# Finer pieces and later transposes in the convolution steps, and the last two experts taken by pairs of images

## The diff under test

In all twelve steps chunks 4 and 5 of the image become pieces of one chunk each instead of one piece of two. The group sums for images 1 and 2 stand after the second and the fourth centre of step 0 instead of after the fourth. The sixteen transposes of the first two images for the experts, two before and two after the tiles of each half of steps 6 and 7, now begin after the first tiles of step 6, and four of them stand after the last tiles of step 7; the split of the first expert's W1 on VectorE moves into step 7's first half. For the first half of step 0, and for both halves of step 11, half of the halo transfers are issued by ScalarE's queue beside SyncE's.

The last two experts (6 and 7) run as four parts: expert 6 for images 0 and 1, expert 7 for images 0 and 1, expert 6 for images 2 and 3, expert 7 for images 2 and 3. Each part is a hidden pass and an output pass, and both experts' weights are loaded and split twice. The results of images 0 and 1 are transposed and added beside the third and the fourth part, those of images 2 and 3 around steps 8 and 9. The stores of images 0 to 2 go out by two chunks instead of four.

```diff
+LAST = NE - 2
+ENDING = ((LAST, 0, LAST), (LAST + 1, 0, LAST + 1), (LAST, 1, LAST + 2), (LAST + 1, 1, LAST + 3))
...
+THIRDS_BY_ACT = ((0, 0), (11, 0), (11, 1),)
...
 def pieces(g):
 
     if g == 0:
-        return [(0, 1), (1, 1), (2, 2), (4, 2), (6, 2)]
-    return [(i, 2) for i in range(0, NCH, 2)]
+        return [(0, 1), (1, 1), (2, 2), (4, 1), (5, 1), (6, 2)]
+    return [(0, 2), (2, 2), (4, 1), (5, 1), (6, 2)]
...
-for _g in range(8, 12):
-    for _i in range(0, NCH, QUAD):
-        _y = [("y", 3, _i + _k) for _k in range(QUAD)] if _g == 8 else []
-        ORDER += _y[:2] + [("c", _g, _i + _k) for _k in range(QUAD)] + _y[2:]
+ORDER += [("c", 8, i) for i in range(QUAD)] + [("y", 3, 0), ("y", 3, 1)]
+ORDER += [("c", 8, i) for i in range(QUAD, NCH)] + [("y", 3, i) for i in range(2, NCH)]
+ORDER += [("c", g, i) for g in range(9, 12) for i in range(NCH)]
 X_NEW_AT = {k: n + 1 for n, k in enumerate(ORDER)}
 
 
 
-PREPARED_AT = 6
+
+PREPARED = {(6, 0, 1): (0, 1), (6, QUAD, 0): (2, 3), (6, QUAD, 1): (4, 5),
+            (7, 0, 0): (6, 7), (7, 0, 1): (8, 9), (7, QUAD, 0): (10, 11),
+            (7, QUAD, 1): (12, 13, 14, 15)}
...
+    def neighbours(t0, t1):
+
+        return ((0, R - 1, -1, max(t0, 1), t1), (1, 0, 1, t0, min(t1, NT - 1)))
+
+    def halo_columns(queue, s, t0, t1, signal):
+
+        for below, row, by, u0, u1 in neighbours(t0, t1):
+            for half in range(2):
+                shifted_rows(queue, s, half * HALF_P + (BELOW if below else ABOVE),
+                             slice(row, P, R), by, u0, u1 - u0, 0, signal)
+
+    def halo_thirds(queue, s, t0, t1, signal):
+
+        for below, row, by, u0, u1 in neighbours(t0, t1):
+            for half in range(2):
+                w = 1 - half
+                shifted_rows(queue, s, half * HALF_P + THIRD + DEAL * NC * below,
+                             slice(w * HALF_P + row, (w + 1) * HALF_P, R),
+                             by, u0, u1 - u0, -1 if w == 1 else 1, signal)
...
             sp.wait_ge(lo_ok, PIECE_OF[g, QUAD] + 1)
-            halo_part(s, 0, NT // 2, halo_a[s])
+            halo_columns(sp, s, 0, NT // 2, halo_a[s])
+            if (g, 0) not in THIRDS_BY_ACT:
+                halo_thirds(sp, s, 0, NT // 2, halo_a[s])
             sp.wait_ge(lo_ok, PIECE_OF[g, NCH - 1] + 1)
-            halo_part(s, NT // 2, NT, halo_b[s])
+            halo_columns(sp, s, NT // 2, NT, halo_b[s])
...
         def load_w1(e):
             if e > 0:
                 sp.wait_ge(w1_ok, e)
-            sp.dma_start(W1F[:], w1[e]).then_inc(w1_in, 16)
+            sp.dma_start(W1F[:], w1[e if e < NE else e - 2]).then_inc(w1_in, 16)
...
         scale_and_bias(0)
-        low_parts(0, 0, 3)
+        low_parts(0, 0, 4)
         scale_and_bias(1)
-        low_parts(0, 3)
+        low_parts(0, 4)
...
-        for g in range(8):
+        slot_free(0)
+        for k in range(5):
+            normalise_piece(k)
+        act.wait_ge(lo_ok, PIECE_OF[0, QUAD] + 1)
+        halo_thirds(act, 0, 0, NT // 2, halo_a[0])
+        normalise_piece(5)
+        for g in range(1, 8):
             normalise(g)
-        for k in range(NCH):
-            xt_high(k)
-        for k in range(NPR):
-            xt_high(NCH + 2 * k)
-            xt_high(NCH + 2 * k + 1)
-            if k == 2:
+        for m in range(2 * NCH):
+            xt_high(m)
+            if m == NCH + 1:
                 split_high(W1F, W1S, w1_in, w1_hi, 0)
...
-        last_hidden(e)
+
+        def ending_hidden(k):
+
+            e, p, load = ENDING[k]
+            act.wait_ge(g2_mm, 4 * LAST + 2 * k)
+            split_high(W2F, W2S, w2_in, w2_hi, load)
+            for ft in range(FT):
+                a = 16 * LAST + FT * k + ft
+                act.wait_ge(hid_ok, a - 1)
+                gelu(e, ft, a)
+                if p == 1:
+                    act.wait_ge(gelu_ok, a + 1)
+                    act.activation(HID[k % 2][:, 0, ft], SCR[:, ft % 2, 0:CH], ACT.Copy, scale=HS
+                                   ).then_inc(hid_hi, 1)
+            if k + 1 < len(ENDING):
+                act.wait_ge(g1_mm, 16 * LAST + FT * (k + 1))
+                split_high(W1F, W1S, w1_in, w1_hi, load + 1)
+
+        def ending_result(k, dh):
+            e, p, _ = ENDING[k]
+            act.wait_ge(g2_mm, 4 * LAST + 2 * k + dh + 1)
+            act.activation(
+                yt_part(e, p, dh),
+                bank(G2_BANK + dh).rearrange("p (t r) -> p t r", r=R),
+                ACT.Identity, bias=BT[:, e * DH + NE * FT + dh:e * DH + NE * FT + dh + 1],
+                scale=1.0 / (HS * WS)).then_inc(yt_ok, 1)
+
+        for k in range(len(ENDING) - 1):
+            ending_hidden(k)
+            for dh in range(DH):
+                ending_result(k, dh)
+        ending_hidden(3)
         slot_free(8)
         normalise_piece(FIRST_PIECE[8])
-        result(e, 1, 0)
         normalise_piece(FIRST_PIECE[8] + 1)
+        ending_result(3, 0)
         normalise_piece(FIRST_PIECE[8] + 2)
-        result(e, 1, 1)
         normalise_piece(FIRST_PIECE[8] + 3)
-
-        def store_half(b, i):
-            act.wait_ge(x_new, X_NEW_AT["c", 8 + b, i + NCH // 2 - 1])
-            act.dma_start(out[b][:, i * CH:(i + NCH // 2) * CH], x_chunk(b, i, NCH // 2)
-                          ).then_inc(out_done, 16)
...
+
+        def store(b):
+            for i in range(0, NCH, 2):
+                act.wait_ge(x_new, X_NEW_AT["c", 8 + b, i + 1])
+                act.dma_start(out[b][:, i * CH:(i + 2) * CH], x_chunk(b, i, 2)
+                              ).then_inc(out_done, 16)
+
+        def last_thirds(half):
+            s = SLOT[11]
+            act.wait_ge(pads_ok[s], 2)
+            act.wait_ge(zero_ok[s], 4)
+            act.wait_ge(conv_mm, 2 * NCH * (HAD[11] + 1))
+            act.wait_ge(lo_ok, PIECE_OF[11, NCH - 1 if half else QUAD] + 1)
+            halo_thirds(act, s, half * NT // 2, (half + 1) * NT // 2, (halo_a, halo_b)[half][s])
 
         for g in range(9, 11):
             normalise(g)
+        store(0)
...
         slot_free(11)
-        for k in range(NPR):
+        for k in range(4):
             normalise_piece(FIRST_PIECE[11] + k)
-            if k % 2:
-                store_half(0, NPR * (k // 2))
+        last_thirds(0)
+        normalise_piece(FIRST_PIECE[11] + 4)
+        last_thirds(1)
         for b in range(1, NB - 1):
-            for i in range(0, NCH, NCH // 2):
-                store_half(b, i)
+            store(b)
...
-                m = NCH * (g - PREPARED_AT) + i
-                if g >= PREPARED_AT:
+                for m in PREPARED.get((g, i, 0), ()):
                     xt_low(m)
-                    xt_low(m + 1)
                 for k in range(QUAD):
                     conv_update(g, i + k)
                 if i > 0:
                     variance(3 + g)
-                if g >= PREPARED_AT:
-                    xt_low(m + 2)
-                    xt_low(m + 3)
+                for m in PREPARED.get((g, i, 1), ()):
+                    xt_low(m)
                 for k in range(QUAD):
                     conv_stats(g, i + k)
                 if i == 0:
                     deviation(3 + g)
-            if g == 7:
-                split_low(W1F, W1S, w1_in, w1_hi, w1_ok, 0)
+                if (g, i) == (7, 0):
+                    split_low(W1F, W1S, w1_in, w1_hi, w1_ok, 0)
             aggregate(4 + g)
...
+        def in_third(ft):
+            if ft in (4, 7):
+                mlp_chunk(0, (4, 7).index(ft))
+
+        def in_fourth(ft):
+            if ft == 2:
+                mlp_chunk(1, 2)
+                variance(12)
+            if ft in (4, 6):
+                mlp_chunk(1, ft // 2 + 1)
+
+        w2_parts(LAST)
+        ending_hidden(0)
+        w2_parts(LAST + 1)
+        ending_hidden(1)
+        w2_parts(LAST + 2)
+        ending_hidden(2, in_third)
+        for i in range(2, NCH):
+            mlp_chunk(0, i)
         aggregate(12)
+        mlp_chunk(1, 0)
+        mlp_chunk(1, 1)
         deviation(12)
-        mlp_chunk(1, 0)
-        variance(12)
-        for i in range(1, NCH):
+        w2_parts(LAST + 3)
+        ending_hidden(3, in_fourth)
+        for i in range(5, NCH):
             mlp_chunk(1, i)
         aggregate(13)
+        deviation(13)
+        variance(13)
         for i in range(NCH):
             mlp_chunk(2, i)
-            if i == 0:
-                deviation(13)
-            if i == 2:
-                variance(13)
         aggregate(14)
-        deviation(14)
-
-        for g in range(8, 12):
+
+        def last_updates(g, i, n):
+
+            for k in range(QUAD):
+                conv_update(g, i + k)
+                if n is not None and k == 0:
+                    deviation(n)
+                if n is not None and k == 1:
+                    variance(n)
+
+        last_updates(8, 0, 14)
+        mlp_chunk(3, 0)
+        mlp_chunk(3, 1)
+        last_updates(8, QUAD, None)
+        for i in range(2, NCH):
+            mlp_chunk(3, i)
```

(206 more changed lines are left out.)

22 lines of the change are left out of this document (7 added, 15 removed).

## The program it belongs to

```
def _gn(v, G=4, eps=1e-05):
    B_, C_, H_, W_ = v.shape
    g = v.reshape(B_, G, C_ // G, H_, W_)
    m = jnp.mean(g, axis=(2, 3, 4), keepdims=True)
    s = jnp.var(g, axis=(2, 3, 4), keepdims=True)
    return ((g - m) / jnp.sqrt(s + eps)).reshape(v.shape)

x = x + _L0_conv_ref(_gn(x), L0_conv_weight, L0_conv_bias)
x = x + _L1_conv_ref(_gn(x), L1_conv_weight, L1_conv_bias)
x = x + _L2_conv_ref(_gn(x), L2_conv_w1, L2_conv_b1, L2_conv_w2, L2_conv_b2)
x = x + _L3_conv_ref(_gn(x), L3_conv_weight, L3_conv_bias)
# L0, L1, L3: 3x3, stride 1, padding 1, 8 channels to 8, plus a bias
# L2: h = gelu(einsum("bend,edf->benf", x, w1) + b1); einsum("benf,efd->bend", h, w2) + b2
```

## Where the time went without the edit

| What | Number |
| --- | --- |
| median of 3 runs | 595.76 us (594.5 to 597.54) |
| the profiled execution's own time | 597.69 us |
| its span in the profile | 595.9 us |
| TensorE busy (matmul) | 532.5 us, 89% |
| VectorE busy | 366.1 us, 61% |
| ScalarE busy | 273.1 us, 46% |
| GpSimd busy | 160.3 us, 27% |

### Profiler output for the unedited kernel

How to read it: one execution, slowest core, us unless ns; L and a number is a source line. 1 busy time by engine, 2 the same in 40 slices (tenths; PEclk the granted TensorE clock), 3 DMA queues, 4 the chain that set the end, 5 groups by cost and what they waited for, 6 DMA issues and landing times.

```text
span 595.9 us, 9048 instructions
## 1 busy us (share of the span) xinstructions
PE 532.5 (89%) x3326; PEld 260.9 (44%) x3326; DVE 366.1 (61%) x648; ACT 273.1 (46%) x318; POOL 160.3 (27%) x169
## 2 busy tenths in 40 slices
PE   1679999796989999999999999999999988786956
PEld 1335445353544444444444444444444445443422
DVE  4669999599676394292490670851933396867323
ACT  2797788223535453362451551633533364455600
POOL 4597888733360000000000000000000012575600
PEclk9869999799799999999999999999999997768998
DMA  8655555521120121012101101210100000323695
GB/s 331 273 129 137 145 135 147 147 73 71 70 71 1 70 72 71 2 68 70 70 0 70 70 21 49 70 70 0 70 0 1 0 2 1 101 70 92 241 312 172
DMA packets 12725, 53.18 MB, mean 89 GB/s; under 512 B 2956, under 2 KB 3084, under 8 KB 9356
## 3 DMA queue, kind: packets, MB, share of 16 engines
q1 hardware_dynamic: 11532, 45.88, 24.6%
q10 hardware_dynamic: 1164, 6.91, 3.0%
HBM read 25.83 MB, written 8.39 MB: 57 GB/s over the span
## 4 chain that ended last, share of the span: by engine, by line
PE 72%; DVE 14%; POOL 4%; DMA 3%; SPq 3%; ACT 3%; issue 2%; DVEq 0%; POOLq 0%; ACTq 0%
PE PS L915 28%; PE PS L894 26%; PE PS L804 7%; PE PS L797 7%; DVE ST L578 5%; DVE X L617 3%; SPq L248 3%; DVE X L633 3%; DMA X<-x 1%; DMA HALO<-XN 1%; POOL XN L342 1%; PE PS L855 1%; DVE XT L626 1%; ACT SCR L426 1%; PE PS L871 1%
## 5 line engine op out<-in xcount | busy, mean ns | idle before, releaser
L894 PE MATMUL PS<-XT,W1S 128*128 (+1 forms) x768 | 171.7, 382 | 7.0 <-DVE W1S L640 6.8
L915 PE MATMUL PS<-HID,W2S 128*128 128x512 f16 x768 | 172.6, 383 | 1.6 <-DVE W2S L640 1.6
L458 ACT ACTIVATE SCR<-PS,CONST 128x512 f32<-128x512 f32 x128 | 87.2, 687 | 75.0 <-PE PS L894 38.8
L894 PEld LDWEIGHTS PS<-XT,W1S 128*128 128x128 f16 x768 | 75.4, 99 | 96.0 <-issue 9.9
L915 PEld LDWEIGHTS PS<-HID,W2S 128*128 128x128 f16 x768 | 75.8, 99 | 89.1 <-issue 3.5
L342 POOL TENSOR_TENSOR XN<-SCR,XN 128x1024 f16<-128x1024 f32 (+1 forms) x49 | 99.2, 2031 | 23.6 <-ACT SCR L426 23.6
L691 DVE SCALAR_TENSOR_TENSOR HID<-SCR,HID 128x512 f16<-128x512 f32 x128 | 88.5, 691 | 14.1 <-ACT HID L479 10.0
L640 DVE SCALAR_TENSOR_TENSOR W2S<-W2F,W2S 128x2048 f16<-128x2048 f32 x8 | 18.3, 2290 | 118.6 <-ACT W2S L454 118.6
L315 POOL MEMSET HALO<- 48x520 f16 x12 | 6.3, 527 | 311.8 <-PE PS L894 311.3
L578 DVE BATCH_NORM_STATS2 ST<-X 128x6 f32<-128x512 f32 x128 | 81.5, 682 | 9.3 <-DMA X<-x 8.2
L421 ACT ACTIVATE XN<-X,SC 128x1024 f16<-128x1024 f32 (+1 forms) x49 | 59.6, 1215 | 53.9 <-POOL SC L333 53.9
(11 more groups left out here) (44 smaller groups left out, 405.5 us busy)
## 6 DMA issues: line engine op xcount, KB each, us to landing
W1F<-w SPq DMA_DIRECT2D x8, 1024.0 KB, 4.8
W2F<-w SPq DMA_DIRECT2D x8, 1024.0 KB, 4.8
HALO<-XN SPq DMA_DIRECT2D x48, 129.9 KB
out<-X ACTq DMA_DIRECT2D x6, 1024.0 KB, 6.3
HALO<-XN SPq DMA_DIRECT2D x48, 121.8 KB
X<-x SPq DMA_DIRECT2D x2, 2048.0 KB, 19.2
HALO<-XN SPq DMA_DIRECT2D x48, 64.9 KB
HALO<-XN SPq DMA_DIRECT2D x48, 60.9 KB
```

The source lines that it names most:

```text
L458: act.activation(SCR[:, ft % 2, 0:CH], bank(ft % G_RING), ACT.Gelu, bias=BT[:, ds(e * FT + ft, 1)], scale=1.0 / (XS * WS)).then_inc(gelu_o ...
L894: mm = pe.matmul(bank(ft % G_RING), W1S[:, w, h * NF + ft * P:h * NF + (ft + 1) * P], rhs, start=(n == 0), stop=(n == 3 * DH - 1))
L915: mm = pe.matmul(bank(G2_BANK + h), W2S[:, w, ft * NW + h * P:ft * NW + (h + 1) * P], HID[p][:, part, ft], start=(ft == 0 and part == 0 an ...
```

## Forecast, written ahead of the run

TensorE bounds the middle, but not the experts' entry or the ending, where it waits. 1.5 + 4 + 2 + 8 + 5 + 2 = 22.5 us takes 595.76 to about 573 us, 8 in 10 between 564 and 583.

## On the chip

Run time went down by 3.4%.

The changed kernel takes 575.85 us (575.58 to 576.91, 4 runs) against 596.23 us for the kernel before in the same comparison: ratio 0.9663, 95% interval 0.9634 to 0.9692, 20.4 us less. The prediction was 573 us, 564 to 583.

The account below looks back on a forecast made before the run.

Parts of the forecast that it names:

- Start and entry to the experts: Steps 0 to 7: 1.5 us from the start, about 4 of 10.4 us of waiting removed where the experts begin.
- the sooner halo of step 0: Start: halo can leave about 5 us sooner, but the second group sum still waits for loads; 1.5 us counted.
- later transposes and an earlier W1 split: Entry to the experts: remove about 4 of 10.4 us of TensorE waits; the rest, VectorE's own work, stays.
- Parts of the last two experts: Experts 6 and 7: the 3.67 us wait and VectorE's slow pace go, less a stall; 2 us gained.
- a stall of some 3 us in the third part: Experts 6 and 7 in four parts: splitting weights twice costs some 3 us in the third part.
- the feared stall of 5 us in each part: Way to the other side: second W1 and W2 loads and splits stall four parts 5 us each; 599 us with longer halo transfers.
- Statistics of image 3 some 8 us sooner by not completing image 2 first: Ending: image 2 need not be complete before step 8, so image 3's statistics come some 8 us sooner than 547.51.
- Last halo and smaller pieces, 5 and 2 us: Ending: half the last halo's issues on ScalarE's queue take 5 us off; smaller last pieces give 2 us.
- the 15 us of step 11 behind the halo: End of the kernel: the 15 us of step 11 behind 580.74 were to stay unchanged.
- The 2 us for smaller last pieces: Ending: smaller last pieces bring a little more, 2 us.

## Looking back

### Why the prediction was right, and which of its steps were not

**The main cause of the outcome.** The change whose absence costs most of the 20.4 us is the taking of the last two experts by pairs of images. With the two experts put back alone the kernel took 589.18 us, 13.3 more than the changed kernel's 575.85. With pairs, the results of images 0 and 1 are added while TensorE still has two parts of expert work, and the statistics of image 1 are ready 5 us before the last output product ends; without them they come 2 us after it, and both group sums, each with a trip through VectorE, leave TensorE idle (1.92 and 2.92 us of waiting), and the granted clock falls: its mean from 480 to 530 us is 0.86 instead of 0.97, and the first twelve centre products of step 8 take 5.14 us instead of 2.63. Second are steps 0 to 7: put back alone, 582.34 us, 6.5 more. The order around steps 8 and 9 put back alone gave 580.12 us, 4.3 more, and the last halo with the stores 579.49 us, 3.6 more. The four sum to 27.7 us and not to 20.4, because they are not independent: the new order without the pairs reaches the statistics of image 3 2.8 us later than the old kernel did, counted from the start of expert 6, so the experiment on the pairs counts that loss too. Up to that point pairs and order together save 8.1 us; the pairs alone save 6.9 under the old order and 10.9 under the new one. So the pairs are the largest part by either count, but by the smaller one hardly larger than steps 0 to 7.

**Start and entry to the experts: right.** The prediction said 1.5 us for the sooner halo of step 0 and 4 us for later transposes and an earlier W1 split. The first output update of step 0 starts 6.2 us sooner (42.07 to 35.88), but by the second half of step 5 only 2.5 us are left (104.30 to 101.78), and the first output product of the experts starts 6.4 us sooner (168.69 to 162.30): 2.5 and 3.9 us. TensorE's 6.8 us wait for the low half of W1 went, but 1.7 us of waiting for a transposed chunk came in its place, and the waits in front of the transposes rose from 5.8 to 7.3 us; together 12.8 us became 9.0. The split is that of one pair of executions. In the six executions with the changed steps 0 to 7 the first output product starts between 159.95 and 163.05 us, and in the kernel with these steps put back at 167.12, so the gain is some 4 to 9 us by the trace and 6.5 by the medians.

**Parts of the last two experts: right direction, too small.** The prediction was 2 us for the stretch from expert 6 to the last output product, with a stall of some 3 us in the third part. The stretch went from 97.4 to 93.0 us, 4.4 us, and the stall measures 2.1 us: 0.53 and 1.57 us before two of the result transposes, which waited for chunks that VectorE added between its hidden work (the first) and behind the split of W1 (the second). No split held up a hidden pass, so the feared stall of 5 us in each part did not appear.

**Statistics of image 3 some 8 us sooner by not completing image 2 first: the step that failed.** The prediction counted these 8 us beside the 2 us of the parts. Between the last output product and these statistics the two traces differ by 3.7 us only; 8.1 us is what both stretches gained together. The order put back alone moved the statistics by 1.2 us. VectorE still has sixteen chunks to add and take statistics of, and it is busy for 27.4 of the 34 us from 499 to 533 us, so at most 6.6 us of the stretch are waiting that an order could still remove. What the order does bring is behind them: the variance sum of image 3 stands after one centre instead of after four at the lower clock, and from the statistics to the last update the kernel needed 37.1 us with the old order and 31.2 with the new.

**Last halo and smaller pieces, 5 and 2 us: undersized, and a term was missing behind it.** From the statistics of image 3 to the last update the kernel went from 45.8 to 31.2 us, 14.6 us. What the prediction called the last halo is that of the first half of step 11; 12.7 of the 14.6 us lie before the tiles that wait for it (33.5 us after the statistics in the kernel before, 20.8 now) and 1.9 behind. Halo and stores make most of it: put back together, the stretch took 41.9 us, 10.6 more. The order around steps 8 and 9, put back alone, costs 5.9 us here; the two overlap. The prediction put the gain down to the second queue. The runs show store traffic beside the halo: the change also moves the stores of images 1 and 2 behind ScalarE's share of step 11's halo, where before they went out beside the halo of its first half. With halo and stores put back, the last issues of that halo took 1.6 to 2.2 us each on SyncE's queue and its last transfer 7.9 us; in the changed kernel the median issue of that queue from 538 us on is 0.6 us. That the stores slow the issues shows with nothing else altered: without the stores of images 0 to 2 no halo issue after 530 us took more than 0.80 us, where the changed kernel, beside the stores of image 0, has issues of up to 2.39 us. The prediction also let the 15 us of step 11 behind the halo stay, though its first tiles ran with a granted clock of 0.50 after a wait of 6.6 us; in the changed kernel TensorE waits 0.6 us for halos in all of steps 8 to 11. The 2 us for smaller last pieces stand in no run by themselves. And it took it that time saved at the halo is time saved at the end. It is not: the stores, now behind the halo, run for 11.1 us after the last update instead of 2.8. Without the stores of images 0 to 2 the kernel took 568.50 us, so they cost 7.35 us. With step 11's halo on SyncE's queue alone ScalarE began its stores 6.4 us sooner, the last update came 9 us later, and the kernel took 577.33 us, only 1.5 more.

**The sum.** Forecast: 5.5 + 2 + 8 + 7 = 22.5 us. Measured in the traces: 6.4 + 4.4 + 3.7 + 14.6 - 8.3 = 20.8 us (20.4 by the medians). That the total held is luck: two terms were too small, one was too large, and one of the opposite sign was missing.

The Trainium skill, DMA: Bandwidth & Descriptors, Rules for kernel authors, says that spreading DMAs over several engines does not help bandwidth, as they share the same DMA engines, and only saves issue time. The runs agree in the total alone: one queue or two for the last halo differ by 1.5 us. For the last update they differ by 9 us, but there the second queue also decides when the stores begin. The same page, Specifications, puts the fabric's ceiling at 435 GB/s; the trace shows 400 and 401 GB/s from 560 to 570 us, below it, with the DMA share at 1.04 and 1.02.

What stays open: one queue for the last halo without any stores was not tried, so what the second queue saves by itself is not shown; nor were the smaller pieces of steps 8 to 11 put back alone. Whether stores of image 1 issued between 540 and 555 us, where DMA moved 71 to 162 GB/s, would shorten the end without slowing the halo was not tried. Steps 0 to 7 were put back only as a whole, so the split of their 6.5 us into start and entry comes from the traces alone.

### What to carry to other kernels

When the next layer needs statistics of whole images, reorder the work before it so that some images are final while the matrix engine still has other work; the gain shows less in the reordered stretch (2.8 us here) than in the first dependent sums behind it (8.1 us), and a new order downstream may be worth nothing, or cost, without it. Before counting an earlier last update as time, add up the output bytes not yet stored at that moment: at 400 GB/s each 2 MB image is 5 us, and traffic held back for the sake of the critical path comes due at the end.

### What the runs showed that was not expected

- Stores on ScalarE's queue lengthen halo issues on SyncE's queue: 0.6 us each while few stores are in flight, 1.0 to 2.0 us beside the stores (550 to 560 us of the kernel with one queue), and the last transfer then needs 6.0 us instead of 4.4. Without the stores of images 0 to 2 no such issue took more than 0.80 us after 530 us.
- Between two executions, a saving of 6.2 us at the first output update shrank to 2.5 us in six steps. (With the same changed start, that update begins anywhere from 34.6 to 38.0 us.) VectorE's updates came every 11.4 us per step from 72.93 to 107.14, where the kernel before had 11.3 with 0.29 us of idle time before them.
- From 560 to 570 us, with little or no work on the engines, the stores run at 400 GB/s with a DMA share of 1.02 to 1.04; the first 30 us of loads reached 321 GB/s at a share of 0.85.
- While TensorE idles in the last 10 us its granted clock is shown at 0.56 on the mean and then at 0.50, the lower of its two levels (1.2 GHz), which costs nothing there.
